# Gate and up weights of a transformer layer prepared in 256-column pieces in their first half, with the orders of the prologue made anew

## The edit

The first half of the gate and up weights (columns 0 to 511) is split in eight pieces of 256 columns where it was four of 512; all eight get their high part on VectorE. The first MLP piece waits for four low parts, which now cover columns 0 to 255, and the fifth piece waits for the next four. The second half keeps its four pieces of 512. The orders of the prologue on all four compute engines are different. On ScalarE the two table loads stand earlier, and `square1(2, 0, 1)`, which waits for the load of the second group of `x`, stands ahead of `qkv_out(1, 1)` and `qk_high(0)`. On TensorE the prologue has 25 `keep_warm` pairs behind `gram(0)` where it had 32. The loop and all behind it are the same. GpSimd's new order, and the later part of the others', are left out below.

```diff
@@ -242,10 +242,11 @@
             return head_bank(t, i)[:, 512 - HH:512]
 
 
-        halves = [(c, which, slice(i * INTER // 2, (i + 1) * INTER // 2)) for i in range(2) for c in range(C) for which in range(2)]
+        spans = [slice(0, INTER // 4), slice(INTER // 4, INTER // 2), slice(INTER // 2, INTER)]
+        halves = [(c, which, cols) for cols in spans for c in range(C) for which in range(2)]
         mlp_w = [tuple(w[:, c, which, cols] for w in (wgu_sb, wgu_hi, wgu_lo)) for c, which, cols in halves]
         mlp_w += [tuple(w[:, 2 * i:2 * i + 2] for w in (wd_sb, wd_hi, wd_lo)) for i in range(J // 2)]
-        W_VECTOR = 4
+        W_VECTOR = 8
 
 
...
@@ -522,7 +523,7 @@
             def weight_high(i):
                 wide, hi, lo = mlp_w[i]
                 n = 0 if i < len(halves) else 1
-                act.wait_ge(*((ld_wgu[i // 4], 16) if n == 0 else (ld_wd, 16)))
+                act.wait_ge(*((ld_wgu[i // 8], 16) if n == 0 else (ld_wd, 16)))
                 act.wait_ge(mlp_scale_done, n + 1)
                 nc.scalar.activation(hi, wide, ACT.Copy, scale=mlp_scale[:, 2 * n + 1:2 * n + 2]).then_inc(w_hi_act, 1)
 
@@ -577,90 +578,90 @@
                 nc.scalar.activation(wo_hi[:], wo_sb[:], ACT.Copy, scale=mlp_scale[:, 2:3]).then_inc(o_w_hi, 1)
 
 
+            load_sin()
             qkv_weight_high()
+            qkv_weight_norms()
             square1(0, 0, None)
-            qkv_weight_norms()
-            load_sin()
+            square1(1, 1, None)
             norm1_high(0, 0, None)
+            rope_tables()
             norm1_high(1, 1, None)
-            square1(1, 1, None)
-            rope_tables()
+            load_exp()
             qkv_out(0, 0)
-            load_exp()
+            square1(2, 0, 1)
+            qkv_out(1, 1)
             qk_high(0)
-            qkv_out(1, 1)
             k_out(0)
             q_out(0)
+            square1(3, 1, 1)
             norm1_high(2, 0, 1)
             qk_high(1)
-            square1(2, 0, 1)
             exps(0, 0)
             exps(0, 1)
-            square1(3, 1, 1)
             p_high(0, 0)
             k_out(1)
             q_out(1)
+            p_high(0, 1)
+            norm1_high(3, 1, 1)
+            o_weight_high()
             qkv_out(2, 0)
-            weight_high(4)
-            o_weight_high()
-            norm1_high(3, 1, 1)
-            p_high(0, 1)
             exps(1, 0)
             exps(1, 1)
             p_high(1, 0)
-            weight_high(5)
+            weight_high(8)
+            c_high(0)
             p_high(1, 1)
-            c_high(0)
-            weight_high(6)
-            weight_high(7)
+            norm1_high(4, 0, 2)
+            weight_high(9)
+            square1(4, 0, 2)
+            c_high(1)
             qk_high(2)
-            c_high(1)
             square2(0, 0)
+            weight_high(10)
             k_out(2)
             q_out(2)
             square2(1, 1)
-            square1(4, 0, 2)
+            qkv_out(3, 1)
...
@@ -894,8 +895,8 @@
                 if i < 2 * J:
                     j, which = divmod(i, 2)
                     q = j // 2
-                    if i in (0, J) and isinstance(m, int) and m == 0:
-                        pe.wait_ge(w_lo, 4 if i == 0 else 8)
+                    if i in (0, J // 2, J) and isinstance(m, int) and m == 0:
+                        pe.wait_ge(w_lo, 4 + i if i < J else 12)
                     if i == 0:
                         wait(pe, h2_lo_done, 2 * m + 2)
                         wait(pe, y_done, 2 * m - 1)
@@ -916,7 +917,7 @@
 
                     s, k = ((0, 0), (0, 1), (1, 0), (0, 2), (1, 1), (1, 2), (0, 3), (1, 3))[i - 2 * J]
                     if s == 0 and isinstance(m, int) and m == 0:
-                        pe.wait_ge(w_lo, 9 + k)
+                        pe.wait_ge(w_lo, 13 + k)
                     if s == 0 and k == 0:
                         wait(pe, m_done, NPAIR * m + 3)
                     if s == 0 and k == 3 and not turned:
@@ -964,73 +965,71 @@
             gram(0)
             keep_warm(2)
             turn_probs(0, 0)
+            spread_tops(0)
             turn_qk(1)
-            spread_tops(0)
+            turn_probs(0, 1)
+            gram(1)
+            context(0, 0)
+            scores(1)
             project_qkv(2, 0)
-            gram(1)
-            scores(1)
             spread_tops(1)
-            turn_probs(0, 1)
-            keep_warm(9)
+            context(0, 1)
+            keep_warm(6)
             turn_probs(1, 0)
-            context(0, 0)
-            context(0, 1)
-            keep_warm(2)
+            keep_warm(4)
             turn_probs(1, 1)
+            turn_context(0, True)
+            keep_warm(6)
+            context(1, 0)
             keep_warm(4)
-            context(1, 0)
-            turn_context(0, True)
-            keep_warm(2)
             context(1, 1)
             project_out(0, True)
             turn_context(1, True)
             project_out(1, True)
             turn_qk(2)
-            keep_warm(4)
+            project_qkv(3, 1)
             scores(2)
             turn_x2(0, 0, None)
-            project_qkv(3, 1)
-            keep_warm(6)
+            turn_x2(1, 1, None)
             turn_probs(2, 0)
-            turn_x2(1, 1, None)
             keep_warm(3)
             turn_probs(2, 1)
             mlp_piece(0, 0, True)
             context(2, 0)
             mlp_piece(0, 1, True)
             context(2, 1)
+            turn_qk(3)
             mlp_piece(0, 2, True)
-            turn_qk(3)
             mlp_piece(0, 3, True)
+            scores(3)
+            mlp_piece(0, 4, True)
             turn_context(2, True)
-            mlp_piece(0, 4, True)
-            scores(3)
             mlp_piece(0, 5, True)
             mlp_piece(0, 6, True)
-            project_qkv(4, 0)
+            mlp_piece(0, 7, True)
             turn_probs(3, 0)
             project_out(2, True)
-            mlp_piece(0, 7, True)
+            project_qkv(4, 0)
             turn_probs(3, 1)
             mlp_piece(0, 8, True)
             mlp_piece(0, 9, True)
...
@@ -1251,7 +1250,7 @@
 
             def weight_high(i):
                 wide, hi, lo = mlp_w[i]
-                dve.wait_ge(ld_wgu[i // 4], 16)
+                dve.wait_ge(ld_wgu[i // 8], 16)
                 dve.wait_ge(mlp_scale_done, 1)
                 nc.vector.tensor_scalar(hi, wide, mlp_scale[:, 1:2], None, ALU.mult).then_inc(w_hi_dve, 1)
 
@@ -1414,100 +1413,108 @@
             norm1_low(1, 1)
             rope(0, 0)
             rope_sum(0)
-            ada_of(1)
             ident_half()
             q_low(0)
+            ada_of(1)
             rope(1, 1)
             rope_sum(1)
             ada_top()
             row_max(0, 0)
             row_max(0, 1)
+            norm1_low(2, 0)
+            gram_top(0)
             q_low(1)
-            gram_top(0)
-            norm1_low(2, 0)
             inv_squares(0)
             p_low(0, 0)
+            gram_top(1)
+            p_low(0, 1)
+            row_max(1, 0)
             weight_high(0)
             weight_high(1)
-            gram_top(1)
-            row_max(1, 0)
             row_max(1, 1)
+            context_sums(0, 0)
+            weight_high(2)
+            context_sums(0, 1)
+            normalise(0, 0)
+            o_weight_low()
+            normalise(0, 1)
+            rope(2, 0)
+            ada_scaled()
+            p_low(1, 0)
             inv_squares(1)
-            o_weight_low()
-            p_low(0, 1)
-            rope(2, 0)
-            context_sums(0, 0)
-            context_sums(0, 1)
-            p_low(1, 0)
-            normalise(0, 0)
-            normalise(0, 1)
+            weight_high(3)
             p_low(1, 1)
+            c_low(0)
             context_sums(1, 0)
-            c_low(0)
             context_sums(1, 1)
             normalise(1, 0)
             normalise(1, 1)
+            weight_high(4)
+            residual(0)
+            norm1_low(3, 1)
             weight_low(0)
-            residual(0)
             c_low(1)
-            norm1_low(3, 1)
+            mlp_unscales()
             residual(1)
-            ada_scaled()
-            weight_high(2)
-            weight_high(3)
+            weight_low(1)
+            weight_low(2)
+            weight_high(5)
             norm2(0, 0)
-            weight_low(1)
             row_max(2, 0)
-            weight_low(2)
             row_max(2, 1)
+            weight_low(3)
             norm2(1, 1)
+            norm1_low(4, 0)
+            weight_high(6)
             rope(3, 1)
-            weight_low(3)
             norm2_low(0)
             norm2_low(1)
+            weight_low(4)
             p_low(2, 0)
             p_low(2, 1)
-            mlp_unscales()
             context_sums(2, 0)
+            weight_high(7)
+            weight_low(5)
             context_sums(2, 1)
             normalise(2, 0)
             normalise(2, 1)
-            weight_low(4)
-            weight_low(5)
             weight_low(6)
```

(99 more changed lines are left out.)

## What the kernel has to compute

```python
def ada_rms(x, t, w, tw):
    n = x * rsqrt(mean(square(x), -1, keepdims=True) + EPS)
    return n * (w * (1.0 + t @ tw.T))[:, None, :]

h = ada_rms(x, time_emb, ln1_w, ln1_tw)
q, k, v = heads(h @ Wq.T), heads(h @ Wk.T), heads(h @ Wv.T)
q, k = apply_rope(q, pos_ids), apply_rope(k, pos_ids)
scores = einsum('bkgsd,bktd->bkgst', grouped(q), k) / sqrt(HD)
ctx = einsum('bkgst,bktd->bkgsd', softmax(scores), v)
x = x + merged(ctx) @ Wo.T
h = ada_rms(x, time_emb, ln2_w, ln2_tw)
return x + (silu(h @ Wg.T) * (h @ Wu.T)) @ Wd.T
```

## Where the time went without the edit

| | before |
|---|---|
| time, median of 3 runs | 239.39 us (239.37 to 239.49) |
| the profiled execution: its time, its span | 239.5 us, 237.6 us |
| TensorE (PE) busy over the span | 226.8 us, 95% |
| VectorE (DVE) busy over the span | 187.3 us, 79% |
| ScalarE (ACT) busy over the span | 174.6 us, 73% |
| TensorE busy, 25 to 80 us / 80 to 200 us | 49.80 of 55 us / 119.48 of 120 us |
| VectorE busy, 25 to 65 us / 80 to 200 us | 39.08 of 40 us / 99.08 of 120 us |
| VectorE busy, 65 to 80 us | 12.89 of 15 us |
| eighteen `keep_warm` matmuls in a row, from 26.69 us | 2.13 us |
| end of `norm2_low(1)` on VectorE, first MLP matmul on TensorE | 44.36 us, 44.46 us |

### Profiler output for the unedited kernel

How to read it: one execution, slowest core, us unless ns; L and a number is a source line. 1 busy time by engine, 2 the same in 40 slices (tenths; PEclk the granted TensorE clock), 3 DMA queues, 4 the chain that set the end, 5 groups by cost and what they waited for, 6 DMA issues and landing times.

```text
span 237.6 us, 6591 instructions
## 1 busy us (share of the span) xinstructions
PE 226.8 (95%) x2338; PEld 194.7 (82%) x2338; DVE 187.3 (79%) x493; ACT 174.6 (73%) x472; POOL 101.6 (43%) x200
## 2 busy tenths in 40 slices
PE   7999879899989999999999999999999999999995
PEld 4788767777878889888888888888888888888884
DVE  2867999999987788779987898788877876885353
ACT  3959987898886879698868878787958793953341
POOL 0243472505664285507560656246542761134140
PEclk9999999999999999999999999999999999999999
DMA  6894435000001000100001000100010001000101
GB/s 194 273 400 161 153 93 175 3 0 4 1 3 44 3 0 4 46 3 0 3 3 44 1 4 3 46 0 3 1 47 4 0 3 44 3 0 1 47 1 47
DMA packets 6417, 11.08 MB, mean 47 GB/s; under 512 B 1136, under 2 KB 2032, under 8 KB 6256
## 3 DMA queue, kind: packets, MB, share of 16 engines
q1 hardware_dynamic: 5952, 10.32, 12.7%
q10 hardware_dynamic: 432, 0.34, 0.4%
HBM read 8.55 MB, written 2.10 MB: 45 GB/s over the span
## 4 chain that ended last, share of the span: by engine, by line
PE 66%; DVE 4%; issue 2%; ACT 2%; ACTq 0%
PE mlp_ps L737 16%; PE mlp_ps L738 15%; PE mlp_ps L739 15%; PE half_ps L844 4%; PE half_ps L853 3%; PE half_ps L835 3%; ACT probs L490 1%; PE bank_b L737 1%; PE bank_a L739 1%; PE bank_a L738 1%; PE bank_a L737 1%; PE mlp_ps L889 1%; PE bank_a L865 1%; PE bank_b L818 1%; PE bank_b L739 1%
## 5 line engine op out<-in xcount | busy, mean ns | idle before, releaser
L737 PE MATMUL mlp_ps<-h_hi,wgu_hi 128*128 128x256 f16 x256 | 70.0, 274 | 1.0 <-issue 0.8
L739 PE MATMUL mlp_ps<-h_hi,wgu_lo 128*128 128x256 f16 x256 | 69.8, 273 | 0.0
L738 PE MATMUL mlp_ps<-h_lo,wgu_hi 128*128 128x256 f16 x256 | 69.8, 273 | 0.0
L358 POOL TENSOR_TENSOR m_lo<-wgu_sb,m_hi 128x512 f16<-128x512 f32 x31 | 36.4, 1174 | 38.1 <-ACT m_hi L540 38.1
L490 ACT ACTIVATE probs<-half_ps,minus_max,unscale 128x128 f32<-128x128 f32 x120 | 45.0, 466 | 3.7 <-DVE minus_max L1198 3.6
L737 PE MATMUL mlp_ps<-wd_hi,m_hi 128*128 128x256 f16 x128 | 35.0, 274 | 0.3 <-POOL m_lo L358 0.3
L738 PE MATMUL mlp_ps<-wd_lo,m_hi 128*128 128x256 f16 x128 | 34.9, 273 | 0.0
L739 PE MATMUL mlp_ps<-wd_hi,m_lo 128*128 128x256 f16 x128 | 34.9, 273 | 0.0
L535 ACT ACTIVATE wgu_sb<-mlp_ps,gate_scale 128x512 f32<-128x512 f32 x32 | 21.9, 686 | 11.3 <-PE mlp_ps L739 11.3
L737 PEld LDWEIGHTS mlp_ps<-h_hi,wgu_hi 128*128 128x128 f16 x256 | 25.0, 98 | 6.3 <-issue 1.3
L1318 DVE SCALAR_TENSOR_TENSOR wgu_sb<-wgu_sb,mlp_ps 128x512 f32<-128x512 f32 x32 | 21.8, 680 | 7.7 <-ACT wgu_sb L535 7.7
(11 more groups left out here) (174 smaller groups left out, 542.5 us busy)
## 6 DMA issues: line engine op xcount, KB each, us to landing
wgu_sb<-in_wgu_dram SPq DMA_DIRECT2D x2, 1024.0 KB, 9.0
xT_sb<-in_xT_dram SPq DMA_DIRECT2D x7, 256.0 KB, 3.0
x_sb<-in_x_dram SPq DMA_DIRECT2D x7, 256.0 KB, 4.6
out_dram<-x_sb SPq DMA_DIRECT2D x7, 256.0 KB, 2.0
wd_sb<-in_wd_dram SPq DMA_DIRECT2D x1, 1024.0 KB, 11.9
tw_sb<-in_tw_dram SPq DMA_DIRECT2D x2, 256.0 KB, 3.6
wqkv_sb<-in_wqkv_dram ACTq DMA_DIRECT2D x1, 320.0 KB, 3.9
x_sb<-in_x_dram SPq DMA_DIRECT2D x2, 128.0 KB, 3.0
```

The lines of the kernel that those rows point to most:

```text
L358: nc.gpsimd.tensor_tensor(m_lo[:, 2 * q:2 * q + 2], act_m[q % 2], m_hi[:, 2 * q:2 * q + 2], ALU.subtract).then_inc(m_lo_done, 1)
L737: nc.tensor.matmul(out_ap, a_hi, b_hi, start=first, stop=False)
L738: nc.tensor.matmul(out_ap, a_hi, b_lo, start=False, stop=False)
L739: return nc.tensor.matmul(out_ap, a_lo, b_hi, start=False, stop=last)
```

## On the chip

Change in run time: +0.88%.

The changed kernel takes 241.27 us (median of 5 runs, 240.6 to 244.49) where the kernel before took 239.37 us: ratio 1.0088, 95% interval 1.005 to 1.0127. It is slower by 1.9 us, and its runs spread over 3.9 us where those of before lay within 0.2 (239.3 to 239.49). The ratio leaves out the run of 244.49 us, more than 1.5% above the fastest, so it is not the quotient of the two medians.

The account below looks back on a forecast made before the run. VectorE was taken to set the pace from 25 to 65 us; 0.85 - 0.8 + 0.1 + 0.95 - 0.7 = +0.4 us, less about 0.1 for a fuller TensorE, gave 239.7 us, range 238.0 to 240.8.

Parts of the forecast that it names:

- The seven removed pairs of zero matmuls: TensorE's prologue: 14 matmuls, 1.7 us, removed where it waits for VectorE anyway; counted as nothing.
- both rivals: Slower: TensorE waits about 1 us behind c_low(2), 240.6 us, chance 0.38; faster: TensorE limits 25 to 70 us, 238.0, 0.36.
- The square waits for the second group of x: ScalarE's early part: square1(2, 0, 1) needs x, landing near 15.7 us, ahead of qk_high(0); scores(0) starts about 0.85 us later.
- VectorE's idle time takes nearly all of this up: VectorE ahead of the first inv_squares: 1.14 us idle absorbs about 0.8 of the 0.85 us delay.
- Ahead of the first MLP piece VectorE's work grows by 0.1 us: VectorE's prologue: four low parts save 1.1 us; three high parts, norm1_low(4, 0) and the unscales take it back, net +0.1.
- the MLP starts about 0.15 us later: Start of the MLP: about 0.15 us later, from 0.85 less about 0.8 plus 0.1 us.
- Behind it VectorE has 0.95 us more to do: VectorE behind the MLP's start: 0.95 us of added work.
- the idle 0.70 us ahead of the last rope absorbs most: VectorE ahead of the last rope: 0.70 us of idle time absorbs most of the 0.95 us added.
- The strongest way to slower: c_low(2) behind six low parts: project_out(2) and the eighth MLP piece wait about 1 us on TensorE; 240.6 us, chance 0.38.

Follow-up runs that it names:

- the pieces alone: The kernel before with eight pieces of 256 columns for the first half and the new waits of TensorE, in the orders of before: 241.52 us, ratio 1.0085.
- The orders alone: The changed kernel with four whole pieces of 512 columns in the first half and the waits of before: 242.06 us, ratio 1.0112.

## Looking back

### Why the prediction was wrong

**The main cause is TensorE's clock: it accounts for about 1.1 of the 1.9 us lost. The other 0.8 us are lost on VectorE's way to the first MLP piece, at full clock.** The new orders leave TensorE waiting 1.47 us for the low part of the second context and 2.19 us for the second normalised residual, and half speed is granted behind such waits: from about 43 to 46 us in the profile of the changed kernel, in other places between 36 and 48 us in others with the same orders. With matmuls on zeros put into just these two waits, and nothing else changed, the median falls from 241.27 to 240.28 us, and to 240.19 us for the nine of its 12 executions whose granted clock was 1.0. The kernel before took 239.37 us beside the changed kernel, and 239.38 us in its executions at a clock of 1.0 beside the filled one. So 1.1 of 1.9 us go with the clock and 0.8 stay. The ratio to before falls further, from 1.0088 (1.005 to 1.0127) to 1.0016 (1.0002 to 1.003), but 11 of the 17 executions of before in that second set had a granted clock of 0.986 and took 240.02 us, so it makes the clock's share too large. The Trainium skill, in "TensorE: Matmul & The Clock Gate", section "What's actually happening", says that a gate passes more or fewer of the clock's pulses by how busy the array has lately been, with levels of 1.2 and 2.4 GHz; the granted 0.50 and 1.00 of this case agree with the two levels.

The share differs from one execution to the next. In the two that were profiled, changed and with both waits filled, the first MLP matmul comes 1.21 and 0.90 us later than before and the loop 1.36 and 0.99 us: there only 0.37 us is the clock's. That execution of the changed kernel was one of its shorter ones, 241.03 us of 240.6 to 244.49, with a granted clock of 0.979; the two longest had 0.969 and 0.96.

Point by point:

- *The seven removed pairs of zero matmuls stand in time that TensorE waits anyway, so they count nothing.* This is the step that failed: it put at nothing what the emptier waits do to TensorE's clock, and both rivals shared the fault, as all looked at TensorE's time and none at its clock. The time was judged rightly. With ten pairs taken out of the kernel before it still took 1.0001 of its time (0.9987 to 1.0015), though half speed was granted there too. But the waits of the new orders are longer and empty, and there fifteen pairs of matmuls on zeros were worth about 1.1 us. They filled the two long waits; the seven pairs put back where they had stood was not tried.
- *The square waits for the second group of x, and the first scores come 0.85 us later.* The wait is real and its size varies: 0.50 us in the profile of the changed kernel, where the load had landed by 14.6 us and not 15.7, and 1.53 us in that of the kernel with both waits filled. The first scores start 0.53 us late, not 0.85. With ScalarE's early order put back up to the first output of the QKV projection the kernel was no faster (1.0121), but the square stood ahead of the query cast there too, so its own price stays open. That VectorE's idle time takes nearly all of this up was right: the first `inv_squares` starts 0.13 us late, with 0.92 us of idle time ahead of it in place of 1.14.
- *Ahead of the first MLP piece VectorE's work grows by 0.1 us, and the MLP starts about 0.15 us later.* This is the second step that failed, by 0.75 us. The sum of the work was right, its order was not counted. With the clock at full speed all along, the last of these parts ends at 45.26 us where it was 44.36. Of these 0.90 us, 0.13 is the late start and 0.07 is work; 0.70 is idle time. VectorE does 0.91 us more ahead of the low part of the second context, which so starts 1.04 us later than before (36.19 and 35.15 us), and 0.84 us less behind it. The late part holds up the output projection and the third scores, which start 1.10 us later (39.33 and 38.23 us), and VectorE, with less left to do in between, waits 0.65 us for them, where it did not wait before. This is read from the two traces; no run with that part moved up alone had a full clock.
- *Behind it VectorE has 0.95 us more to do, and the idle 0.70 us ahead of the last rope absorbs most.* It came out for the changed kernel at full clock: from the first MLP matmul to the loop it loses only 0.09 us more (0.90 and 0.99 us), and the idle time ahead of the last rope is gone, with 0.37 us left ahead of the last `x2n` in front of the loop. It is wrong for the pieces by themselves. Put into the orders of before they cost a ratio of 1.0085 (1.0069 to 1.0101). In the profiled execution, at full clock throughout, the four low parts of 256 columns that moved behind the wait of the first MLP piece, 4 x 0.39 = 1.56 us, came through almost whole, as 1.44 us at the ninth MLP piece and 1.43 us at the loop, and the idle 0.70 us stayed at 0.69. Each split of a low part adds about 0.12 us on VectorE (2 x 0.39 - 0.66). The Trainium skill, "VectorE: DVE Perf Modes", section "The TRN2 errata — SBUF-src ops pay a fixed extra latency per instruction", says that a fixed cost is paid per instruction and advises tiles of 512 elements or more; the trace agrees, as half the columns took 0.39 of 0.66 us.
- *The strongest way to slower: the third `c_low` comes behind six low parts, 240.6 us.* This was the right chain for the pieces in the old orders, but not for the changed kernel: with its two waits filled the third `c_low` starts 3.2 us later than before (53.85 us) and the ninth MLP piece 2.0 us later (56.58 us), yet the loop only 0.99 us. In the old orders it was a matter of VectorE's sum, not of which part comes first: with the pieces alone and three low parts moved behind the softmax maxima TensorE waited for the first gated product instead, and the ratio was 1.0105 (1.0087 to 1.0122).

The two halves of the change do not add up. The orders alone gave 1.0112 (1.0085 to 1.0139), the pieces alone 1.0085, both together 1.0088. In the new orders the first MLP matmul starts at 45.67 us with the small pieces and at 47.49 us without, which may cover what they cost; but this comparison holds clock drops of different length on both sides, and how the orders alone fare at full clock was not tried. Nor is the changed kernel with three of VectorE's places put back, 1.0133 (1.0104 to 1.0162), a clean test: half speed was granted there for some 10 us, and it hit the projection that the new order puts ahead of the third scores.

Open: how the clock's share would come out with many executions of both kernels compared at like clock, as the 1.1 us rest on two sets of runs; and where the longest executions had their half speed, as none was profiled. The half speed between 9 and 15.5 us came and went in profiles of kernels alike, and with it absent the kernel was still slow (1.0121). In the two profiles compared above the first scores start at 18.54 us with it and at 18.55 us without; as the square waited 1.0 us longer for its load in the second, this gives no price for it. What decides on it stays open as well, and so does why the kernel before takes some 0.6 us more in its executions at 0.986, none of which was profiled.

### What to carry to other kernels

Before taking matmuls on zeros out of a wait, or letting a new order lengthen one, ask what TensorE's clock will be for the critical work right behind it: taking ten pairs out of waits cost nothing in the old order, and the clock behind the longer waits of the new one about 0.5%. Letting the first piece start earlier is worth something only if the work that is put off behind it has slack; in the old order VectorE was full there, and it came through almost whole. An equal sum of work is not an equal finish: what the next engine waits for must not slip back in the order. Judge a reordering with the clock held up by fillers, and compare executions of like granted clock, on both sides; otherwise each variant is a draw of other clock drops.

### What was not expected of the hardware

- Half speed was granted behind idle times of 1.9 and 2.2 us, and behind shorter ones in a row (0.36, 1.47 and 0.47 us between 34 and 38 us), and then for 3 to 10 us.
- When it falls is not fixed by the order of the work: kernels with the same waits had it at 43 to 46 us or at 38 to 41 us.
- A granted clock of 1.0 in the profile does not show the pace of TensorE's first 14 us: in the kernel before, at 1.0 throughout, the QKV matmuls start 0.27 us apart until about 13.7 us and 0.15 us apart behind that. The changed kernel has 0.27 us between them too, at a granted 0.50.
- The spread of the times tells of half speed: 240.6 to 244.49 us over 5 runs with the two waits empty, 239.39 to 240.69 us over 12 runs with them filled. The kernel before is not free of it: beside the filled kernel its 17 runs went from 239.11 to 240.13 us, the shorter six at a granted clock of 1.0 and the longer eleven at 0.986.
